# The low part of each expert weight: an accumulating DMA in place of a GpSimd subtraction

## The chip, the cores and the metric

One core of a Trainium2 chip runs the program. The metric is the device time of one execution in microseconds (us). Five engines run side by side, each with its own instruction queue: TensorE (PE, with its weight loads PEld), VectorE (DVE), ScalarE (ACT), GpSimd (POOL) and SyncE (SP). They are held together by semaphores. DMA transfers are issued from the queues of SP, ACT and POOL.

## The reference

The input is 8 sequences of 128 tokens with 256 channels. Three blocks follow one another, each closed by a residual and a layer norm: a recurrent attention block, a second recurrent block against a context, and a mixture of 32 experts of which each token uses 8. Only the last matters here:

```python
logits = x @ router_w.T
rw, sel = jax.lax.top_k(softmax(logits), 8)
rw = rw / jnp.sum(rw, axis=-1, keepdims=True)
# for every expert e, with w_e the token's weight for it (0 where not chosen):
h = jax.nn.silu(x @ wg) * (x @ wu)
acc = acc + h @ wd * w_e[:, None]
```

## The kernel before

Tokens lie along the free axis and channels along the 128 partitions. The first two blocks are computed in four units of 256 tokens. The experts are computed for two halves of 512 tokens, and each half needs the first two blocks of its own units only. So the program has three stages: units 0 and 1 alone (to about 80 us), then the experts of the first half with the rest of units 2 and 3 woven in "beside" them (to about 220 us), then the experts of the second half, almost alone.

**Expert steps.** The weights of all experts are cut into 24 tiles of 128 x 768 float32 (384 KB): gate, up and down parts of 256 columns each. A half runs through all 24 tiles, so there are 48 steps n = 0 to 47. To keep precision with the matrix engine's rounded type (float32r), every float32 operand is split in two: a rounded upper part and the remainder. For a weight tile w that is `whi` (upper) and `wlo` (low). Step n does on PE: six matmuls of the gate part (`up(0, n)`, line 1069: whi by x2h, whi by x2l, wlo by x2h, for two channel halves), six of the down part of step n - 4 (`down`, line 1080), six of the up part (`up(1, n)`). ACT computes the silu of the gate sum (`silu`, line 371), DVE multiplies (`hidden`, 782), POOL (first half) or DVE (second half) multiplies with the router's gates (`weigh`, 240 or 774), ACT rounds the result (`upper_h`, 377) and DVE takes its remainder (`rest_h`, 789).

**How a weight tile comes to be.** SP loads tile w from HBM into one of two buffers, `raw[w % 2]` (`refill`, 191 to 193). ACT rounds it into `whi[w % 8]` (`upper_w`, 365). POOL subtracts, `wlo = raw - whi` (`rest_w`, 226). Both must be done before SP may load tile w + 2 into the same buffer. ACT's program is a fixed order: in step n it has `upper_h(n - 3)`, `silu(n)`, `upper_w(n + 3)`, then the work of the units beside it. POOL's is `rest_w(n + 3)`, then `weigh(n)` in the first half, and `rest_w` alone in the second. SP has the refills in order of w, with a load of the gates (256 KB, line 201) behind every third. PE's `up(0, n)` waits for whi of tile n, and ahead of its wlo matmuls for wlo. A group of 8 slots holds the finished tiles.

The lines that set the order of a tile's work:

```python
RAWS, GATES_KEPT, H_KEPT, HALVED = 2, 3, 4, 2
LAG, AHEAD, EARLY = 4, 3, 4
sp.wait_ge(s["w_hi"], w - RAWS + 1)     # refill(w)
sp.wait_ge(s["w_lo"], w - RAWS + 1)
act.wait_ge(s_raw[w % RAWS], 16 * (w // RAWS + 1))   # upper_w(w)
if EARLY < n + AHEAD < STEPS_ALL:       # POOL's loop over n
    rest_w(n + AHEAD)
```

Of the kernel before, what the change touches and what calls it, by code (L numbers as in the profile page):

```python
# [19 lines left out]
SLOTS = 8  # L20
RAWS, GATES_KEPT, H_KEPT, HALVED = 2, 3, 4, 2
# [12 lines left out]
def build(nc, xT, ctxT, wproj, vecs, routerT, experts, eye, out):  # L34
    f32, f32r = mybir.dt.float32, mybir.dt.float32r
    ALU, ACT, AX = mybir.AluOpType, mybir.ActivationFunctionType, mybir.AxisListType
    ds = bass.ds
    es = ExitStack()
    with es:
        def sb(name, shape, dt=f32):  # L40
            return es.enter_context(nc.sbuf_tensor(name, shape, dt))

        def sem(name):
            return es.enter_context(nc.semaphore(name))
# [35 lines left out]
        for j in range(2):  # L80
            w = Unit()
# [15 lines left out]
        def unit(u):  # L97
            return units[u % 2]
# [17 lines left out]
        raw = [sb(f"raw{i}", [P, 3 * DIM]) for i in range(RAWS)]  # L116
        whi = [sb(f"whi{i}", [P, 3 * DIM], f32r) for i in range(SLOTS)]
        wlo = [sb(f"wlo{i}", [P, 3 * DIM], f32r) for i in range(SLOTS)]
        sg = [sb(f"sg{i}", [P, HT]) for i in range(2)]
        h = [sb(f"h{i}", [P, HT]) for i in range(H_KEPT)]  # L120
        hh = [sb(f"hh{i}", [P, HT], f32r) for i in range(HALVED)]
        hl = [sb(f"hl{i}", [P, HT], f32r) for i in range(HALVED)]


        z3 = dx[:, :, :, :].rearrange("p c b s -> p c (b s)")
        sq3 = rmix[:, :, :, :].rearrange("p c b s -> p c (b s)")
        rows3 = ctx[:, :, :, :].rearrange("p c b s -> p c (b s)")
        r03, vr3 = rows3[:, 0, :], rows3[:, 1, :]
# [11 lines left out]
        def pc(b):  # L140
# [11 lines left out]
            kept_r relu_k e2 e1 e2v num1 den1 rden1 wkv y1 o_proj x1 w_parts ramp ln_boost tables heads e0 ek ekv ee ev  # L152
            p_scan q_scan num2 den2 lnd rd0 gd rdn yn x2 x2h x2l
            logits top shifted ex zsum rz probs best marked chosen csum rcs gate gateT_ps gateT
            w_hi w_lo g u silu h weighed weighed_b hh hl down out z3 mean3 cen3 sq3 var3 lnv3 r03 r0sq3 vr3 rn3
            y3 sums""".split()
        s = {n: sem("s_" + n) for n in names}
        s_z, s_mean, s_cen, s_sq, s_var, s_lnv, s_r0, s_r0sq, s_vr, s_rn = (
            [sem(f"s_{n}{i}") for i in (1, 2)]
            for n in "z mean cen sq var lnv r0 r0sq vr rn".split())  # L160
        s_raw = [sem(f"raw{i}_in") for i in range(RAWS)]
        s_rows = sem("gate_rows_out")
        s_gates = [sem(f"gates_in{i}") for i in range(GATES_KEPT)]

        def need(eng, sm, n):

            if not isinstance(n, int) or n > 0:
                eng.wait_ge(sm, n)

        def wait_weighed(eng, n):  # L170
            eng.wait_ge(s["weighed" if n < TILES else "weighed_b"], n % TILES + 1)
# [4 lines left out]
        @block.sync  # L176
        def _(sp):
            hs = SEQS // 2
            sp.wait_ge(s["pads"], 1)
            for c in range(CH):  # L180
                sp.dma_start(x[:, c, 0:hs, 1:PAD], xT[:, c, 0:hs, :]).then_inc(s_x[0], 16)
            sp.dma_start(wp[:, K_, :, :], wproj[:, K_, :, :]).then_inc(s_wp[0], 16)
            sp.dma_start(wp[:, K_ + 1:, :, :], wproj[:, K_ + 1:, :, :]).then_inc(s_wp[1], 16)
            for c in range(CH):
                sp.dma_start(x[:, c, hs:SEQS, 1:PAD], xT[:, c, hs:SEQS, :]).then_inc(s_x[1], 16)
            sp.dma_start(ctx[:, :, :, :], ctxT).then_inc(s_ctx, 16)
            for w in range(RAWS):
                sp.dma_start(raw[w][:, :], experts[w]).then_inc(s_raw[w], 16)

            def refill(w):  # L190
                sp.wait_ge(s["w_hi"], w - RAWS + 1)
                sp.wait_ge(s["w_lo"], w - RAWS + 1)
                sp.dma_start(raw[w % RAWS][:, :], experts[w % TILES]).then_inc(s_raw[w % RAWS], 16)

            def load_gates(q):
                hf, gr = q // GROUPS, q % GROUPS
                if gr < GATES_KEPT:
                    sp.wait_ge(s_rows, 16 * (hf + 1))
                if q >= GATES_KEPT:
                    wait_weighed(sp, PARTS * (q - GATES_KEPT + 1) - 1)  # L200
                sp.dma_start(gates[:, q % GATES_KEPT, :],
                             gate_rows[hf, EG * gr:EG * (gr + 1), :].unsqueeze(1).to_broadcast([EG, IG, HT])
                             ).then_inc(s_gates[q % GATES_KEPT], 16)

            for w in range(RAWS, STEPS_ALL):
                refill(w)
                if w == EARLY:
                    for q in range(GATES_KEPT):
                        load_gates(q)
                if w % PARTS == PARTS - 1 and w // PARTS >= GATES_KEPT:  # L210
                    load_gates(w // PARTS)
            for k, (a, b) in enumerate(parts3):
                sp.wait_ge(s["y3"], k + 1)
                sp.dma_start(out[:, :, a:b], z3[:, :, a:b]).then_inc(s["out"], 16)
            sp.wait_ge(s["out"], 16 * len(parts3))


        @block.gpsimd
        def _(pool):
            nc.gpsimd.memset(x[:, :, :, 0:1], 0.0).then_inc(s["pads"], 1)  # L220
            for un in units:
                for t_ in (un.ek, un.ekv):
                    nc.gpsimd.memset(t_[:, :, 0:1], 0.0).then_inc(s["pads"], 1)
            def rest_w(w):
                pool.wait_ge(s["w_hi"], w + 1)
                nc.gpsimd.tensor_tensor(wlo[w % SLOTS][:, :], raw[w % RAWS][:, :],  # L226
                                        whi[w % SLOTS][:, :].bitcast(f32),
                                        ALU.subtract).then_inc(s["w_lo"], 1)

            def weigh1(u):  # L230
                un = unit(u)
                pool.wait_ge(s["num1"], SEGS * (u + 1))
                pool.wait_ge(s["rden1"], CH * (u + 1))
                nc.gpsimd.tensor_tensor(un.num1, un.num1, un.den1, ALU.mult).then_inc(s["wkv"], 1)

            def weigh(n):
                q, kept = n // PARTS, h[n % H_KEPT]
                pool.wait_ge(s_gates[q % GATES_KEPT], 16 * (q // GATES_KEPT + 1))
                pool.wait_ge(s["h"], n + 1)
                nc.gpsimd.tensor_tensor(kept[:, :], kept[:, :], gates[:, q % GATES_KEPT, :],  # L240
                                        ALU.mult).then_inc(s["weighed"], 1)


            weigh1(0)
            for w in range(EARLY + 1):
                rest_w(w)
            for n in range(STEPS_ALL):
                if EARLY < n + AHEAD < STEPS_ALL:
                    rest_w(n + AHEAD)
                if n < TILES:  # L250
                    weigh(n)
# [3 lines left out]
        def _(act):  # L255
# [106 lines left out]
            def upper_w(w):  # L362
                act.wait_ge(s_raw[w % RAWS], 16 * (w // RAWS + 1))
                need(act, s["down"], w - SLOTS + 1)
                nc.scalar.activation(whi[w % SLOTS][:, :], raw[w % RAWS][:, :], ACT.Copy).then_inc(s["w_hi"], 1)  # L365

            def silu(n):
                i = n % 2
                act.wait_ge(s["g"], n + 1)
                need(act, s["h"], n - 1)  # L370
                nc.scalar.activation(sg[i][:, :], ps[:, 4 + 2 * i, :], ACT.Silu).then_inc(s["silu"], 1)  # L371
# [20 lines left out]
            silu_r(1)  # L392
            square(0, 0)
            upper_w(0)
            exp_ln()
            first_rstd(0, 0)
# [4 lines left out]
            keep_k(2)  # L401
            first_rden2(0)
            upper_w(1)
            first_rden2(1)
            square(1, 0)
# [7 lines left out]
            exps1(2)  # L413
            upper_x2(1)
            upper_w(2)
            upper_w(3)
            router_exp(0)
# [567 lines left out]
        def _(pe):  # L985
# [72 lines left out]
            def up(which, n):  # L1058
                i, w_, hf = n % 2, n % SLOTS, n // TILES
                if which == 0:  # L1060
                    pe.wait_ge(s["w_hi"], n + 1)
                need(pe, s["silu" if which == 0 else "h"], n - 1)
                parts = [(k, whi, x_) for k in range(CH) for x_ in (x2h, x2l)]
                parts += [(k, wlo, x2h) for k in range(CH)]
                for m, (k, part, x_) in enumerate(parts):
                    a = which * DIM + k * P
                    if part is wlo and which == 0:
                        pe.wait_ge(s["w_lo"], n + 1)
                    last = mm(ps[:, 4 + 2 * i + which, :], part[w_][:, a:a + P],  # L1069
                              x_[:, k, hf * HT:(hf + 1) * HT], start=(m == 0), stop=(m == len(parts) - 1))  # L1070
                last.then_inc(s["g" if which == 0 else "u"], 1)
# [161 lines left out]
```

## Time and profile before

| | us |
|---|---|
| median of 3 runs | 347.79 (347.48 to 349.66) |
| the profiled execution, whole | 348.5 |
| its span (first to last instruction) | 346.6 |

| engine | busy us | share of the span |
|---|---|---|
| PE | 277.4 | 80% |
| PEld | 216.5 | 62% |
| DVE | 240.8 | 69% |
| ACT | 169.1 | 49% |
| POOL | 131.7 | 38% |

The profiled execution is 0.7 us above the median, and 1.9 us of it lie outside the span. Busy shares are averages over stages that have different limits: DVE is near full where the units run beside the experts, PE where the experts run alone. A row of a timeline gives start, duration, engine, line and operation, and in brackets how long the engine sat idle before it and what released it. Rows of the chain of waits are pieces of the path that ended last. Consecutive instructions of an engine can overlap a little at their ends (an ACT copy of 0.84 us is followed by the next after 0.73).

### The profile page before, as it was taken

The numbers are of one execution on the slowest core, as the hardware profiler recorded it, in microseconds if no ns is written. First come the engines' busy times: TensorE is split into PE (matmuls) and PEld (weight loads), VectorE is DVE, ScalarE is ACT, GpSimd is POOL, SyncE is SP. The second block draws the span as 40 slices with busy tenths as digits, with TensorE's granted clock in tenths as the row PEclk, the third lists the DMA queues.
The fourth block names the chain that finished last, engine by engine and source line by source line (L and its number), as shares of the span: only waits on it lengthen the run. The fifth ranks groups of instructions, "written<-read, shape, count | busy, mean of one in ns | idle before, by whom it ended". The sixth has DMA issues, their size and how long they took to land.

```text
span 346.6 us, 3546 instructions
## 1 busy us (share of the span) xinstructions
PE 277.4 (80%) x1126; PEld 216.5 (62%) x1126; DVE 240.8 (69%) x373; ACT 169.1 (49%) x268; POOL 131.7 (38%) x82
## 2 busy tenths in 40 slices
PE   0865744867575987776879989999999999999972
PEld 0653533655464865565658867888877778888751
DVE  6799799789946949999973478244553954444443
ACT  3670731566206767535526962444435844443333
POOL 0010210042028736574866455744433454442000
PEclk9996968896998998999999998999999999999997
DMA  6700101010142221221413233333322343340001
GB/s 187 279 0 1 45 1 47 0 43 2 42 148 90 93 76 45 89 80 45 121 50 120 57 110 100 121 115 106 99 95 89 98 134 103 123 159 23 0 2 61
DMA packets 12930, 27.73 MB, mean 80 GB/s; under 512 B 1328, under 2 KB 4016, under 8 KB 12784
## 3 DMA queue, kind: packets, MB, share of 16 engines
q1 hardware_dynamic: 12384, 27.27, 24.6%
q10 hardware_dynamic: 528, 0.24, 0.3%
q8 instruction: 9, 0.15, 0.2%
q14 instruction: 9, 0.07, 0.1%
HBM read 26.32 MB, written 1.18 MB: 79 GB/s over the span
## 4 chain that ended last, share of the span: by engine, by line
PE 52%; DVE 28%; DMA 6%; issue 6%; ACT 5%; SPq 1%; DVEq 0%; POOL 0%; ACTq 0%; POOLq 0%
PE ps L1069 28%; PE ps L1080 17%; DVE hl L789 4%; DMA raw<-in_experts 3%; DMA x<-in_xT 3%; PE ps L991 2%; DVE slot L697 2%; PE ps L1164 2%; DVE slot L726 2%; PE ps L1032 1%; DVE slot L685 1%; DVE h L782 1%; DVE slot L732 1%; PE ps L1025 1%; DVE slot L703 1%
## 5 line engine op out<-in xcount | busy, mean ns | idle before, releaser
L226 POOL TENSOR_TENSOR wlo<-raw,whi 128x768 fp32r<-128x768 f32 x48 | 94.3, 1965 | 123.6 <-ACT whi L365 119.0
L1069 PE MATMUL ps<-x2h,whi 128*128 128x512 f32 x192 | 81.1, 422 | 7.1 <-issue 2.8
L1069 PE MATMUL ps<-x2l,whi 128*128 128x512 f32 x192 | 77.7, 405 | 0.0
L782 DVE TENSOR_TENSOR h<-ps,sg 128x512 f32<-128x512 f32 x48 | 32.9, 684 | 61.4 <-PE ps L1069 61.4
L371 ACT ACTIVATE sg<-ps 128x512 f32<-128x512 f32 x48 | 28.6, 597 | 70.6 <-PE ps L1069 68.4
L1069 PE MATMUL ps<-x2h,wlo 128*128 128x512 f32 x192 | 61.4, 402 | 0.0
L1080 PE MATMUL ps<-hh,whi 128*128 128x512 f32 x96 | 39.9, 416 | 20.8 <-DVE hl L789 20.8
L240 POOL TENSOR_TENSOR h<-h,gates 128x512 f32<-128x512 f32 x24 | 36.4, 1517 | 37.4 <-DVE h L782 26.0
L1069 PEld LDWEIGHTS ps<-x2h,whi 128*128 128x128 f32 x192 | 37.7, 196 | 17.2 <-issue 3.4
L789 DVE TENSOR_TENSOR hl<-h,hh 128x512 fp32r<-128x512 f32 x48 | 43.4, 906 | 7.1 <-ACT hh L377 7.1
L365 ACT ACTIVATE whi<-raw 128x768 fp32r<-128x768 f32 x48 | 40.0, 836 | 13.9 <-DMA raw<-in_experts 13.9
L1069 PEld LDWEIGHTS ps<-x2l,whi 128*128 128x128 f32 x192 | 37.7, 196 | 8.9 <-issue 0.5
L1069 PEld LDWEIGHTS ps<-x2h,wlo 128*128 128x128 f32 x192 | 36.9, 192 | 9.2
L1080 PE MATMUL ps<-hh,wlo 128*128 128x512 f32 x96 | 38.9, 405 | 0.0
L1080 PE MATMUL ps<-hl,whi 128*128 128x512 f32 x96 | 38.7, 403 | 0.0
L377 ACT ACTIVATE hh<-h 128x512 fp32r<-128x512 f32 x48 | 30.1, 627 | 15.0 <-PE ps L1080 12.2
L1080 PEld LDWEIGHTS ps<-hh,whi 128*128 128x128 f32 x96 | 18.4, 191 | 29.5 <-issue 18.8
L991 PE MATMUL ps<-slot,wp 128*128 128x256 f32 x64 | 18.8, 449 | 16.5 <-DMA wp<-in_wproj 8.5
L991 PEld LDWEIGHTS ps<-slot,wp 128*128 128x128 f32 x64 | 14.0, 226 | 20.3 <-DMA wp<-in_wproj 8.5
L1080 PEld LDWEIGHTS ps<-hh,wlo 128*128 128x128 f32 x96 | 18.7, 195 | 4.7
L1080 PEld LDWEIGHTS ps<-hl,whi 128*128 128x128 f32 x96 | 18.5, 193 | 3.7
L774 DVE TENSOR_TENSOR h<-h,gates 128x512 f32<-128x512 f32 x24 | 17.5, 731 | 2.5
(122 smaller groups left out, 328.5 us busy)
## 6 DMA issues: line engine op xcount, KB each, us to landing
raw<-in_experts SPq DMA_DIRECT2D x48, 384.0 KB, 3.0
gates<-gate_rows SPq DMA_DIRECT2D x16, 256.0 KB
x<-in_xT SPq DMA_DIRECT2D x4, 256.0 KB, 6.0
ctx<-in_ctxT SPq DMA_DIRECT2D x1, 1024.0 KB, 9.9
wp<-in_wproj SPq DMA_DIRECT2D x1, 768.0 KB, 8.0
out<-dx SPq DMA_DIRECT2D x1, 512.0 KB, 6.4
out<-dx SPq DMA_DIRECT2D x2, 256.0 KB, 2.4
wp<-in_wproj SPq DMA_DIRECT2D x1, 256.0 KB, 6.5
```

The costliest lines, as they stand in the source:

```text
L226: nc.gpsimd.tensor_tensor(wlo[w % SLOTS][:, :], raw[w % RAWS][:, :], whi[w % SLOTS][:, :].bitcast(f32), ALU.subtract).then_inc(s["w_lo"], 1)
L240: nc.gpsimd.tensor_tensor(kept[:, :], kept[:, :], gates[:, q % GATES_KEPT, :], ALU.mult).then_inc(s["weighed"], 1)
L365: nc.scalar.activation(whi[w % SLOTS][:, :], raw[w % RAWS][:, :], ACT.Copy).then_inc(s["w_hi"], 1)
L371: nc.scalar.activation(sg[i][:, :], ps[:, 4 + 2 * i, :], ACT.Silu).then_inc(s["silu"], 1)
L377: nc.scalar.activation(hh[i][:, :], h[n % H_KEPT][:, :], ACT.Copy).then_inc(s["hh"], 1)
L697: nc.vector.tensor_tensor_scan(line(un.qst), decays, line(un.ek), 0.0, ALU.mult, ALU.add).then_inc(s["q_scan"], 1)
L774: nc.vector.tensor_tensor(kept[:, :], kept[:, :], gates[:, q % GATES_KEPT, :], ALU.mult).then_inc(s["weighed_b"], 1)
L782: nc.vector.tensor_tensor(h[n % H_KEPT][:, :], ps[:, 5 + 2 * i, :], sg[i][:, :], ALU.mult).then_inc(s["h"], 1)
L789: nc.vector.tensor_tensor(hl[i][:, :], h[n % H_KEPT][:, :], hh[i][:, :].bitcast(f32), ALU.subtract).then_inc(s["hl"], 1)
L991: last = mm(pc(b)[:, mo, :], wp[:, which, k, mo * P:(mo + 1) * P], src(k), start=(k == 0), stop=(k == CH - 1))
L1069: last = mm(ps[:, 4 + 2 * i + which, :], part[w_][:, a:a + P], x_[:, k, hf * HT:(hf + 1) * HT], start=(m == 0), stop=(m == len(parts) - 1))
L1080: last = mm(ps[:, 2 * hf + mo, :], w__[w_][:, a:a + P], h_[i][:, :], start=False, stop=n == STEPS_ALL - 1 and w__ is wlo)
```

## The change

After the upper part, ACT writes a second copy of the raw tile into the low slot with the sign turned, rounded to float32r as the upper part is: `wlo = -round(raw)`. POOL then issues a DMA from its own queue that adds the raw tile to it, SBUF to SBUF, float32 source and float32r destination: `wlo = wlo + raw`. The subtraction on POOL is gone. The one semaphore `w_lo` becomes two, one for each raw buffer, that rise by 16 when the DMA has landed; SP's refill and PE's first wlo matmul of a step wait for those.

```diff
@@ refill(w), SP
                 sp.wait_ge(s["w_hi"], w - RAWS + 1)
-                sp.wait_ge(s["w_lo"], w - RAWS + 1)
+                sp.wait_ge(s_lo[w % RAWS], 16 * (w // RAWS))
                 sp.dma_start(raw[w % RAWS][:, :], experts[w % TILES]).then_inc(s_raw[w % RAWS], 16)
@@ rest_w(w), POOL
-                pool.wait_ge(s["w_hi"], w + 1)
-                nc.gpsimd.tensor_tensor(wlo[w % SLOTS][:, :], raw[w % RAWS][:, :],
-                                        whi[w % SLOTS][:, :].bitcast(f32),
-                                        ALU.subtract).then_inc(s["w_lo"], 1)
+                pool.wait_ge(s["w_neg"], w + 1)
+                nc.gpsimd.dma_start(wlo[w % SLOTS][:, :], raw[w % RAWS][:, :],
+                                    accum_op=ALU.add).then_inc(s_lo[w % RAWS], 16)
@@ upper_w(w), ACT
                 nc.scalar.activation(whi[w % SLOTS][:, :], raw[w % RAWS][:, :], ACT.Copy).then_inc(s["w_hi"], 1)
+                nc.scalar.activation(wlo[w % SLOTS][:, :], raw[w % RAWS][:, :], ACT.Copy,
+                                     scale=-1.0).then_inc(s["w_neg"], 1)
@@ up(which, n), PE
                     if part is wlo and which == 0:
-                        pe.wait_ge(s["w_lo"], n + 1)
+                        pe.wait_ge(s_lo[n % RAWS], 16 * (n // RAWS + 1))
```

ACT's queue late in the second half, two and a half steps of it before the change (lines 371, 365 and 377 are silu, the upper part of a weight, the upper part of h):

```order
L371 ACTIVATE sg<-ps 128x512 [waits s_h,s_g]
L365 ACTIVATE whi<-raw 128x768 [waits s_down,raw0_in]
L377 ACTIVATE hh<-h 128x512 [waits s_down,s_weighed_b]
L371 ACTIVATE sg<-ps 128x512 [waits s_h,s_g]
L365 ACTIVATE whi<-raw 128x768 [waits s_down,raw1_in]
```

and the same queue with the change (two lines down in the file, so 373 and 379 are silu and the upper part of h):

```order
L373 ACTIVATE sg<-ps 128x512 [waits s_h,s_g]
L365 ACTIVATE whi<-raw 128x768 [waits s_down,raw1_in]
L366 ACTIVATE wlo<-raw 128x768
L379 ACTIVATE hh<-h 128x512 [waits s_down,s_weighed_b]
L373 ACTIVATE sg<-ps 128x512 [waits s_h,s_g]
```

One more ACT instruction of the size of the upper copy stands in every step, behind the upper copy and ahead of `upper_h`, and it waits for nothing of its own.

POOL's queue at the start of the expert steps, before and with the change as one piece of the difference (line 240 is `weigh`):

```order
-L226 TENSOR_TENSOR wlo<-raw,whi 128x768 [waits s_w_hi] x5
+L227 DMA wlo<-raw 128x768 [waits s_w_neg] x5
 L240 TENSOR_TENSOR h<-h,gates 128x512 [waits s_h,gates_in0] x2
-L226 TENSOR_TENSOR wlo<-raw,whi 128x768 [waits s_w_hi]
+L227 DMA wlo<-raw 128x768 [waits s_w_neg]
 L240 TENSOR_TENSOR h<-h,gates 128x512 [waits s_h,gates_in0]
```

Each subtraction has become the issue of one DMA at the same place; nothing else moved on POOL, and its `weigh` instructions keep their places.

## Rows read from the trace of the kernel before

**Rows 1.** The page: the span by engine, busy us, share, instructions.
```profile
PE 277.4 (80%) x1126; PEld 216.5 (62%) x1126; DVE 240.8 (69%) x373; ACT 169.1 (49%) x268; POOL 131.7 (38%) x82
```

**Rows 2.** By stretch: us, PE, PEld, DVE, ACT, POOL busy (count), clock, DMA, GB/s.
```profile
104.00:131.00 27.00, 22.06 (x89) 17.83 (x90) 19.64 (x22) 18.85 (x29) 17.14 (x10) 0.94 0.25 83
131.00:164.00 33.00, 24.36 (x97) 18.46 (x96) 32.79 (x32) 18.95 (x26) 20.45 (x11) 0.95 0.21 68
164.00:219.00 55.00, 49.53 (x216) 39.32 (x215) 37.41 (x59) 29.54 (x46) 35.15 (x22) 0.97 0.29 90
280.00:332.00 52.00, 51.01 (x219) 40.84 (x218) 24.62 (x38) 21.08 (x33) 16.65 (x9) 1.00 0.24 79
```

**Rows 3.** The chain of waits in the second half: start us, us, what.
```profile
295.33 1.39 PE ps L1080 x6
296.72 2.80 PE ps L1069 x12
```

**Rows 4.** Timeline of ACT, one step of the second half.
```profile
295.36 0.60 ACT L371 ACTIVATE sg<-ps 128x512 f32<-128x512 f32 x1 [2.11 <-PE ps L1069]
295.86 0.84 ACT L365 ACTIVATE whi<-raw 128x768 fp32r<-128x768 f32 x1
296.82 0.63 ACT L377 ACTIVATE hh<-h 128x512 fp32r<-128x512 f32 x1
299.56 0.60 ACT L371 ACTIVATE sg<-ps 128x512 f32<-128x512 f32 x1 [2.11 <-PE ps L1069]
```

**Rows 5.** Timelines of POOL and of SP's queue, the same step.
```profile
296.77 1.85 POOL L226 TENSOR_TENSOR wlo<-raw,whi 128x768 fp32r<-128x768 f32 x1 [2.35 <-ACT whi L365]
...
298.69 0.33 SPq L193 DMA_DIRECT2D raw<-in_experts  x1
```

**Rows 6.** Timeline of ACT: the upper copies of tiles 5, 26 and 47.
```profile
104.08 0.84 ACT L365 ACTIVATE whi<-raw 128x768 fp32r<-128x768 f32 x1 [11.61 <-DMA raw<-in_experts]
...
219.89 0.84 ACT L365 ACTIVATE whi<-raw 128x768 fp32r<-128x768 f32 x1
...
312.63 0.84 ACT L365 ACTIVATE whi<-raw 128x768 fp32r<-128x768 f32 x1
```

**Rows 7.** Instructions that touch raw: duration ns, landing; DMA queue; waits (us, times, longest).
```profile
L226 POOL TENSOR_TENSOR wlo<-raw,whi x48: 1790/1848/2755, 36.5 to 313.5; 128x768 fp32r<-128x768 f32 x48
DMA to landing us min/median/max: 2.7/3.0/11.4
q1 hardware_dynamic: 12384, 27.27, 24.6%
SPq L192 <- POOL wlo L226: 254.7, 44, 31.0
ACT whi L365 <- DMA raw<-in_experts: 13.9, 2, 11.6
```

**Rows 8.** Timeline of DVE: operations that meet POOL, and one that does not.
```profile
105.47 1.88 DVE L789 TENSOR_TENSOR hl<-h,hh 128x512 fp32r<-128x512 f32 x1 [3.96 <-ACT hh L377]
...
155.29 2.22 DVE L732 TENSOR_TENSOR slot<-slot,slot 128x512 f32<-128x512 f32 x1
...
174.72 0.69 DVE L732 TENSOR_TENSOR slot<-slot,slot 128x512 f32<-128x512 f32 x1
...
211.42 2.31 DVE L789 TENSOR_TENSOR hl<-h,hh 128x512 fp32r<-128x512 f32 x1
```

**Rows 9.** Timeline of ACT at the first expert steps.
```profile
72.95 1.56 ACT L365 ACTIVATE whi<-raw 128x768 fp32r<-128x768 f32 x2
...
82.16 0.84 ACT L365 ACTIVATE whi<-raw 128x768 fp32r<-128x768 f32 x1
82.89 0.83 ACT L279 ACTIVATE rmix<-ps,vec 128x256 f32<-128x256 f32 x2
```

**Rows 10.** By stretch, around a wait of PE for DVE (columns as in rows 2).
```profile
206.80:208.70 1.90, 0.00 (x0) 0.00 (x0) 1.80 (x6) 1.29 (x2) 0.21 (x1) 1.00 0.33 79
...
209.80:213.10 3.30, 3.30 (x9) 2.46 (x8) 3.30 (x3) 0.00 (x0) 3.30 (x2) 0.50 0.00 0
```

More of the change, by code:

```diff
@@ L154, in build @@
             logits top shifted ex zsum rz probs best marked chosen csum rcs gate gateT_ps gateT
-            w_hi w_lo g u silu h weighed weighed_b hh hl down out z3 mean3 cen3 sq3 var3 lnv3 r03 r0sq3 vr3 rn3
+            w_hi w_neg g u silu h weighed weighed_b hh hl down out z3 mean3 cen3 sq3 var3 lnv3 r03 r0sq3 vr3 rn3
             y3 sums""".split()
@@ L161, in build @@
         s_raw = [sem(f"raw{i}_in") for i in range(RAWS)]
+        s_lo = [sem(f"w_lo{i}") for i in range(RAWS)]
         s_rows = sem("gate_rows_out")
```

## Prediction

> **What bounds the kernel now.** I read the page's busy shares first [rows 1]: no engine is full over the whole span, so the stretches must be read apart. The busy times by stretch [rows 2] show two regimes. From 131 to 164 us DVE is busy 32.8 of 33.0 us and PE 24.4: DVE bounds the first half where units 2 and 3 run beside the experts. From 280 to 332 us PE is busy 51.0 of 52.0 us. The chain of waits there is nothing but PE: six down matmuls in 1.39 us and twelve gate and up matmuls in 2.80 us, so 4.19 us a step [rows 3], and ACT's silus stand 299.56 - 295.36 = 4.20 us apart [rows 4].
>
> The third reading is the loop that makes a weight tile, since the change sits in it. In the second half the upper copy starts at 295.86, the subtraction at 296.77, it takes 1.85, and SP issues the next load into that buffer at 298.69 [rows 4, 5]. The load lands 3.0 us after its issue (median) [rows 7]. One turn of a buffer takes 298.69 - 295.86 + 3.0 = 5.8 us; with two buffers there are two steps, 8.4 us, for it. So 2.6 us of slack, and the loop is hidden. SP's refill wait for POOL, 254.7 us in total [rows 7], is that slack and the slot order, and costs nothing today. For sums over a half I use the upper copies of tiles 5, 26 and 47 [rows 6]: 21 steps take 219.89 - 104.08 = 115.8 us in the first half (5.51 a step) and 312.63 - 219.89 = 92.7 us in the second (4.42 a step, since the norm of the first half's output is woven in).
>
> **The change, part by part.**
>
> *The negative copy.* One more ACT copy of the same shape: 0.84 us [rows 6]. In the second half it lies in ACT's idle time: ACT waits 2.11 us for PE ahead of each silu [rows 4], so 1.3 us of cover are left. It costs nothing there by itself, but 0.84 us inside the buffer's turn. In the first half ACT is busy 18.95 of 33 and 29.5 of 55 us [rows 2], also not the bound.
>
> *The subtraction goes.* POOL no longer reads SBUF for 1.85 us a tile. That gives something on DVE, which is slowed when both run: the same L732 takes 2.22 us at 155.29 and 0.69 at 174.72; L789 takes 1.88 at 105.47 and 2.31 at 211.42 [rows 8]. Going through DVE's timeline from 104 to 219 us, 14 operations that lie mostly under a subtraction are longer than the shortest of their kind by 19.9 us together (the first and the last of them are the L789 rows). Eight of these lie between 131 and 175 us, where DVE is the bound, with 12.5 us. Some will meet `weigh` on POOL instead, so I take 10 us as the possible gain of the first half. In the second half PE covers it; I take 0, at best 1 us.
>
> *The accumulating DMA.* Call A the time from POOL's release by the negative copy to the landing of the DMA. No row shows a DMA from POOL's queue, a DMA from SBUF to SBUF or one that adds, so A is bounded from its neighbours. The low bound is that it costs what a load of the same 384 KB costs: 3.0 us [rows 7]. The high bound is three such trips in a row (read, read, write): 9.0 us. Between them I add up. The main queue moved 27.27 MB in 24.6% of the span on 16 engines [rows 7], 85.3 us, so one tile of 0.393 MB takes all engines for 1.23 us; an adding DMA has to fetch two operands, so 3.0 + 1.2 = 4.2. POOL builds the request itself: between SP's issue of 0.33 us [rows 5] and POOL's own 1.85 us over the same tile; I take 1.0, so 5.2. And the engines are shared: when the loop has no slack, the load of one buffer runs while the other buffer's addition runs, and each holds the engines for 1.2 to 2.5 us; I take 0.6 for that. A = 5.8 us, an estimate.
>
> On the two operands: the Trainium skill, Collectives: The Full Stack, section on the bandwidth ceiling, says that a reduce step reads two sources and so runs at about half the rate of a copy, the addition itself being free. By that the middle term is the 4.2 above, which is where I have put it; no trace here shows it yet.
>
> *The buffer's turn.* It becomes upper copy 0.84 + negative copy 0.84 + release of POOL 0.1 + A + release of SP 0.1 (298.69 follows the subtraction's end at 298.62) + load 3.0 = 4.9 + A. With two buffers the steps can't come faster than (4.9 + A)/2. It is hidden while A is under 2 x 4.42 - 4.9 = 3.9 us. Behind it: when a load is late, ACT stands in `upper_w(n + 3)`, its order being fixed, so `upper_h(n - 2)` and `silu(n + 1)` queue behind it, and PE's `up` waits for the silu; there is no way around. With A = 5.8 a turn is 10.7 us and a step 5.35.
>
> *Second half:* 21 x 5.35 = 112.4 against 92.7, **+19.6 us**.
>
> *First half:* the bound from the loop is 112.4; without it the stretch would be 115.8 - 10 = 105.8. The loop decides, and some steps are longer than that for other reasons (table loads, waits on DVE) and can't be made up by two buffers; I add 3.4 us for those, about one stall. So 115.8 against 115.8, **0 us**: the gain on DVE is eaten by the loop.
>
> *The start:* tile 4 uses tile 2's buffer. The upper copy of tile 2 starts at 72.95 and that of tile 4 at 82.16 [rows 9]. Now it may start at 72.95 + 10.7 = 83.65, 1.5 us later, and the negative copy of 0.84 stands ahead of the copy at 82.89 for which PE waits. 2.3 us, less a little overlap: **+2 us**. The stall at 104.08, where tile 5 waits 11.61 us behind the gates' loads [rows 6], only moves by this.
>
> *Sum:* the profiled execution took 348.5. 348.5 + 2 + 0 + 19.6 = 370.1; the median lies 0.7 below the profiled one, so 369.
>
> The same sum, less the 0.7 us, for other values of A, with the first half as the larger of 105.8 + 2 and 21 turns/2 + 3.4:
>
> - A = 3.0: start +0.8, first half -8, second -1: 340
> - A = 4.2: step 4.55, start +1, first half -8, second +2.8: 344
> - A = 5.8: 369
> - A = 7.4: step 6.15, start +4, first half +17, second +36: 405
> - A = 9.0: step 6.95, start +5, first half +34, second +53: 440
>
> One microsecond of A is worth some 20 us above 4.5, because it enters 42 half-turns.
>
> **Rivals.**
>
> *Faster: the DMA stays hidden and DVE gains.* If A is at or below 4.2 us, the loop stays near the PE-bound step of 4.42, and what remains is the relief of DVE between 131 and 175 us: 340 to 344. For it speaks that DVE's slow rows are plain [rows 8] and that A need only be 1.2 us above a plain load. Against it that the request is made by POOL and that something must be read twice. It decides at A = 4.4. [...]
>
> *Much slower: the addition runs at its own slow pace.* Eight rows of 3 KB on each engine, each read, added and written before the next, could cost more than the second read. A of 7.4 to 9 gives 405 to 440; beyond, A of 12 gives a step of 8.4 and about 505. Nothing in the trace speaks for or against it, since nothing adds.
>
> *The clock.* With gaps in every step the granted clock of PE might fall. After a wait of 2 us PE ran at 0.50, the 1.2 GHz level, for 3.3 us [rows 10]. If that happened throughout the second half, PE's own step would be about 8 us and the time 348.5 + 21 x 3.6 - 0.7 = 423. Against it: from 131 to 164 us PE was busy 74% of the time, and the clock was 0.95 [rows 2]; my forecast has 4.19 of 5.35 us, 78%.
>
> *ACT as the bound.* Its step would be about 0.5 + 0.73 + 0.84 + 0.63 = 2.7 of 4.2 us [rows 4]: not reached.
>
> **How the numbers follow.** The forecast, A between 4.6 and 7.4, has 0.60. The faster rival has 0.18. Between the two, A from 4.2 to 4.6, the gain and the loss cancel, 0.08. The slow addition beyond 7.4 has 0.11 and the clock 0.03. Within 1% of the time before (344.3 to 351.3) is about what a measurement can tell from no change; faster by more than that is 0.18, the same 0.08, slower 0.74. The range reaches from 342 (A = 3.9) to 405 (A = 7.4); I leave out about 0.08 below and 0.12 above.
>
> **What would show it.** In the profile of the changed kernel: DMAs on a queue of POOL's with landings near 5.8 us; ACT's upper copies waiting for the load of raw in nearly every step of the second half, where before there were two such waits, 13.9 us in all [rows 7]; steps of 5.3 us there; PE busy near 78% from 230 to 310 us with the clock near 1; DVE's L789 near 0.7 us except where `weigh` runs; the first half neither longer nor shorter by more than 5 us. If the upper copies of the second half still start 4.4 us apart, A is under 3.9 and I am wrong in its size. If the first half is shorter by 8 us, the loop didn't decide there.

## The result, and the profile after

| | before | changed |
|---|---|---|
| median of 4 runs, us | 347.63 (345.13 to 349.66) | 368.86 (365.33 to 371.15) |
| ratio | | 1.058, 95% interval 1.047 to 1.069 |
| the profiled execution, whole | 348.5 | 365.3 |
| its span | 346.6 | 363.5 |

The change makes the kernel 5.8% slower. Ratios leave out the executions that were more than 1.5% slower than the fastest of the same kernel, and the medians keep them, so a ratio can differ a little from the quotient of two medians. The profiled execution of the changed kernel happens to be the fastest of its four, 3.5 us under their median, so sums below are made against 363.5, and the median is some 3 us worse than they say.

The page's busy times, which answer to [rows 1], then the queue that is new, the engines in the chain of waits, and the landings:

```profile
PE 283.2 (78%) x1126; PEld 217.7 (60%) x1126; DVE 223.4 (61%) x373; ACT 200.3 (55%) x316; POOL 76.7 (21%) x82
...
q0 software_dynamic: 6912, 18.88, 29.3%
q1 hardware_dynamic: 12384, 27.27, 24.1%
...
DMA 35%; PE 17%; DVE 14%; issue 14%; ACT 14%; POOL 4%; SPq 1%; ACTq 0%; DVEq 0%; POOLq 0%
DMA wlo<-raw 17%; DMA raw<-in_experts 15%; PE ps L1071 7%; PE ps L1082 5%; ACT wlo L366 4%; DMA x<-in_xT 2%; POOL h L240 2%; ACT whi L365 2%; PE ps L993 2%; DVE hl L791 2%; ACT L382 1%; PE ps L1027 1%; PE ps L1166 1%; ACT hh L379 1%; DVE slot L699 1%
...
raw<-in_experts SPq DMA_DIRECT2D x48, 384.0 KB, 3.5
wlo<-raw POOLq DMA_DIRECT2D x48, 384.0 KB, 4.3
```

POOL lost 55 us of work (of the 77 that are left, 42 go into issuing the adding DMAs), DVE 17; ACT gained 31. The chain is now led by the two DMAs of the weight loop, the adding one (wlo<-raw, 17%) and the load (15%). By stretch (columns as in rows 2):

```profile
104.00:131.00 27.00, 20.11 (x75) 16.16 (x76) 14.62 (x18) 19.36 (x30) 10.82 (x10) 0.79 0.61 134
131.00:164.00 33.00, 30.88 (x130) 23.66 (x128) 31.04 (x37) 27.74 (x40) 14.04 (x12) 1.00 0.63 149
164.00:219.00 55.00, 49.12 (x213) 38.93 (x213) 33.32 (x56) 35.97 (x56) 21.71 (x21) 0.97 0.70 161
280.00:330.00 50.00, 45.18 (x180) 33.69 (x179) 19.68 (x31) 24.40 (x39) 8.60 (x10) 0.97 0.69 155
```

In the second half (last row) PE is no longer full, and the 16 DMA engines are busy 0.69 of the time in place of 0.24 [rows 2]. The waits (us in total, times, longest) show who waits:

```profile
ACT whi L365 <- DMA raw<-in_experts: 94.3, 28, 12.8
DVE hl L791 <- ACT hh L379: 64.3, 25, 8.2
PE ps L1082 <- DVE hl L791: 29.3, 17, 10.1
SPq L193 <- DMA wlo<-raw: 280.1, 44, 35.4
```

ACT's upper copy waits for a load 28 times and 94.3 us, where it was twice and 13.9 us [rows 7]; behind it stand hh, hl and PE's down matmuls. The chain of waits through one turn of a buffer, late in the second half (start us, us, what; short pieces left out):

```profile
294.01 4.17 DMA wlo<-raw
...
298.24 6.01 DMA raw<-in_experts
...
305.03 0.84 ACT wlo L366
305.87 0.28 issue
306.15 5.93 DMA wlo<-raw
```

From one adding DMA to that of the same buffer two tiles later it is 306.15 - 294.01 = 12.1 us, and nothing but the loop is in it; the average turn of the second half, below, is shorter. One of the loads took 6.01 us. Four loads of the second half took over 5 us, this one among them, and each was issued within 2.4 us of a load of the gates, here

```profile
296.34 0.68 SPq L202 DMA_DIRECT2D gates<-gate_rows  x1
```

In the kernel before, with the same gates' loads, no load of the second half took over 4.4 us. So the gates' loads may have a part in the slow ones, beside the adding DMA; no run takes them away.

The upper copies of tiles 5, 26 and 47, which answer to [rows 6], and the last silu:

```profile
104.69 0.84 ACT L365 ACTIVATE whi<-raw 128x768 fp32r<-128x768 f32 x1 [12.82 <-DMA raw<-in_experts]
...
218.37 0.83 ACT L365 ACTIVATE whi<-raw 128x768 fp32r<-128x768 f32 x1
...
332.42 0.85 ACT L365 ACTIVATE whi<-raw 128x768 fp32r<-128x768 f32 x1 [2.73 <-DMA raw<-in_experts]
...
341.35 0.60 ACT L373 ACTIVATE sg<-ps 128x512 f32<-128x512 f32 x1 [3.61 <-PE ps L1071]
```

| stretch | before | after | forecast | measured |
|---|---|---|---|---|
| start, to tile 5 | 104.1 | 104.7 | +2 | +0.6 |
| first half, tiles 5 to 26 | 115.8 | 113.7 | 0 | -2.1 |
| second half, tiles 26 to 47 | 92.7 | 114.05 | +19.6 | +21.3 |
| from tile 47 to the end | 34.0 | 31.1 | none | -2.9 |
| span | 346.6 | 363.5 | +21.6 | +16.9 |

The loss sits where the forecast put it, in the second half: 5.43 us a step, a turn of 10.86.

### The profile page after: what moved, and what is told of

It is laid out like the page before. It is cut to its first block, busy times and chain, and to the rows that moved or that the text cites. A ratio compares the mean times of both kernels' runs of the same rounds, so it can differ in the third digit from the quotient of the medians.

```text
span 363.5 us, 3594 instructions
## 1 busy us (share of the span) xinstructions
PE 283.2 (78%) x1126; PEld 217.7 (60%) x1126; DVE 223.4 (61%) x373; ACT 200.3 (55%) x316; POOL 76.7 (21%) x82
## 3 DMA queue, kind: packets, MB, share of 16 engines
q0 software_dynamic: 6912, 18.88, 29.3%
## 4 chain that ended last, share of the span: by engine, by line
DMA 35%; PE 17%; DVE 14%; issue 14%; ACT 14%; POOL 4%; SPq 1%; ACTq 0%; DVEq 0%; POOLq 0%
DMA wlo<-raw 17%; DMA raw<-in_experts 15%; PE ps L1071 7%; PE ps L1082 5%; ACT wlo L366 4%; DMA x<-in_xT 2%; POOL h L240 2%; ACT whi L365 2%; PE ps L993 2%; DVE hl L791 2%; ACT L382 1%; PE ps L1027 1%; PE ps L1166 1%; ACT hh L379 1%; DVE slot L699 1%
## 5 line engine op out<-in xcount | busy, mean ns | idle before, releaser
L365 ACT ACTIVATE whi<-raw 128x768 fp32r<-128x768 f32 x48 | 40.4, 841 | 94.4 <-DMA raw<-in_experts 94.3
L227 POOL DMA_DIRECT2D wlo<-raw x48 | 41.8, 870 | 215.5 <-ACT wlo L366 215.3
L1071 PE MATMUL ps<-x2h,wlo 128*128 128x512 f32 x192 | 62.6, 408 | 5.1 <-DMA wlo<-raw 5.1
L1082 PE MATMUL ps<-hh,whi 128*128 128x512 f32 x96 | 40.8, 425 | 29.4 <-DVE hl L791 29.3
L366 ACT ACTIVATE wlo<-raw 128x768 fp32r<-128x768 f32 x48 | 39.8, 830 | 0.0
L993 PE MATMUL ps<-slot,wp 128*128 128x256 f32 x64 | 19.9, 469 | 14.2 <-DMA wp<-in_wproj 8.8
L993 PEld LDWEIGHTS ps<-slot,wp 128*128 128x128 f32 x64 | 15.1, 241 | 17.9 <-DMA wp<-in_wproj 8.8
```

The costliest lines, as they stand in the source:

```text
L227: nc.gpsimd.dma_start(wlo[w % SLOTS][:, :], raw[w % RAWS][:, :], accum_op=ALU.add).then_inc(s_lo[w % RAWS], 16)
L366: nc.scalar.activation(wlo[w % SLOTS][:, :], raw[w % RAWS][:, :], ACT.Copy, scale=-1.0).then_inc(s["w_neg"], 1)
L993: last = mm(pc(b)[:, mo, :], wp[:, which, k, mo * P:(mo + 1) * P], src(k), start=(k == 0), stop=(k == CH - 1))
L1082: last = mm(ps[:, 2 * hf + mo, :], w__[w_][:, a:a + P], h_[i][:, :], start=False, stop=n == STEPS_ALL - 1 and w__ is wlo)
```

## The experiments

The theory: a raw buffer's turn (upper copy, negative copy, adding DMA, load), divided by the number of buffers, sets the step. Rivals: the DMA engines are full; ACT's extra copy is the loss; and, for what is gained beside it, that POOL's reads are not what slows DVE. The table has the medians and, from the timelines of each profiled execution, the length of both stretches between the upper copies of tiles 5, 26 and 47.

| run | us | ratio to before | first | second |
|---|---|---|---|---|
| changed kernel | 368.9 | 1.058 (1.047 to 1.069) | 113.7 | 114.0 |
| its turn shared by three buffers | 339.7 | 0.975 (0.967 to 0.983) | 104.4 | 98.3 |
| before, three buffers | 350.3 | 1.007 (1.003 to 1.012) | 117.5 | 92.7 |
| negative copy first | 359.8 | 1.033 (1.025 to 1.042) | 111.9 | 112.7 |
| plain copy, no addition | 343.5 | 0.987 (0.980 to 0.995) | 105.4 | 102.0 |
| three buffers and POOL reads | 356.4 | 1.022 (1.015 to 1.029) | 117.5 | 99.7 |
| three buffers and POOL writes | 338.0 | 0.969 (0.961 to 0.976) | 100.3 | 99.2 |
| before, with the negative copy | 352.5 | 1.012 (1.004 to 1.021) | 117.3 | 93.1 |
| three buffers, negative copy first | 337.1 | 0.968 (0.962 to 0.975) | 102.0 | 96.1 |
| half-sized addition | 346.1 | 0.994 (0.989 to 0.998) | 107.2 | 101.4 |
| half-sized load | 347.9 | 1.002 (0.997 to 1.006) | 108.2 | 107.4 |

### Three buffers

```diff
-RAWS, GATES_KEPT, H_KEPT, HALVED = 2, 3, 4, 2
+RAWS, GATES_KEPT, H_KEPT, HALVED = 3, 3, 4, 2
```

> The changed kernel with three raw buffers in place of two. The theory: the loss is the turn of a buffer (upper copy, negative copy, adding DMA, load), two steps of which it must fit into. Changed, the upper copies of tiles 5 and 7 stand 9.6 us apart, those of 42 and 44 11.3. Divided by three buffers that is 3.2 to 3.8 us a step, under PE's 4.19, so the loop is hidden again: the second half's 21 steps go back from 114 us to some 93, the first half shows the relief of DVE (about 106 in place of 113.7), and the time is 340 us (336 to 346). Rival, the DMA engines are the limit (their share is 0.7 in the second half against 0.24 to 0.37 before): no buffer helps, 360 us or more. Rival, the extra ACT copy is the loss: 360 or more too.

339.7 us, in the theory's range: one more buffer takes back the whole loss and 7 us more (346.4 is the median of before beside it). The page's queues and the waits of this run:

```profile
q0 software_dynamic: 6912, 18.88, 31.2%
q1 hardware_dynamic: 12384, 27.27, 26.2%
...
ACT whi L365 <- DMA raw<-in_experts: 29.7, 8, 12.5
```

The same bytes pass in less time, so the engines were not full. ACT waits for a load 8 times, not 28. The second half is 98.3, not 92.7: with the engines this busy some turns still exceed three steps. The DMAs themselves are slower than with two buffers (means over the 21 tiles of the second half: 6.3 us in place of 4.8 for the adding DMA, 4.6 in place of 3.8 for the load), but now three steps are there to cover a turn. And the extra copy on ACT is there as before, so it isn't the loss either.

The control is the same edit in the kernel before:

> The kernel before with three raw buffers: the control for the run above. The theory: its loop had 2.6 us of slack in the second half, so nothing is gained there; in the first half two loads were waited for (13.9 us in all, of which 11.6 behind the gates' loads, which a buffer doesn't move, and 2.3 at tile 7, which it does). 346 us, 343 to 348. The difference to the run above is then what the removal of the subtraction from POOL is worth once the loop is hidden: 4 to 8 us. Rival, two buffers limited the kernel before as well: 335 us or less.

350.3 us, 0.7% slower and above my range. The second half is 92.7 as before, to the tenth: two buffers did not limit it. The first half is 1.7 us longer; PE's granted clock was 0.93 there:

```profile
104.00:220.00 116.00, 99.64 (x401) 78.03 (x400) 86.43 (x109) 67.12 (x100) 70.98 (x41) 0.93 0.25 79
```

Before it was 0.94 to 0.97 over the same time [rows 2]. Why the clock differs I did not test. With three buffers on both sides the change is worth 350.3 - 339.7 = 10.6 us of gain, more than the 4 to 8 that I expected; against the kernel before as it stands, with its two buffers, it is 6.7 us.

### The turn made shorter

```diff
-                nc.scalar.activation(whi[w % SLOTS][:, :], raw[w % RAWS][:, :], ACT.Copy).then_inc(s["w_hi"], 1)
                 nc.scalar.activation(wlo[w % SLOTS][:, :], raw[w % RAWS][:, :], ACT.Copy,
                                      scale=-1.0).then_inc(s["w_neg"], 1)
+                nc.scalar.activation(whi[w % SLOTS][:, :], raw[w % RAWS][:, :], ACT.Copy).then_inc(s["w_hi"], 1)
```

> The changed kernel with the two ACT copies in the other order: the negative copy first, then the upper one. The work is the same. The theory: POOL is released 0.74 us sooner, the upper copy then runs beside the adding DMA, and the turn is 0.74 us shorter, 0.37 a step. Over 42 steps at most 15.5 us; some steps have other limits, so 357 us (352 to 362). Rivals, DMA engines or ACT's busy time as the limit: the work is the same, so 366 to 370.

359.8 us, 9.1 less, for the same work in another order: both rivals (366 to 370) fall. Of the 15.5 us at most, 9 came. The landings of the second half say where some of the rest went (issues from 220 to 310 us, KB, median us to landing; the changed kernel first, then this run):

```profile
wlo<-raw POOLq DMA_DIRECT2D x17, 384.0 KB, 4.3
raw<-in_experts SPq DMA_DIRECT2D x17, 384.0 KB, 3.3
```

```profile
raw<-in_experts SPq DMA_DIRECT2D x18, 384.0 KB, 3.7
wlo<-raw POOLq DMA_DIRECT2D x17, 384.0 KB, 5.0
```

Both DMAs became slower, the loads by 0.4 us and the adding DMAs by 0.7. These are medians; the means over the 21 tiles of the second half went from 3.8 to 3.9 and from 4.8 to 5.2. My reading is that a shorter turn packs them closer and they get into each other's way; this pair alone doesn't prove it. The turn is no fixed sum. The profiled executions are 4.6 us apart and the medians 9.1, so how much was given back I can't say to better than some microseconds.

### What the adding DMA costs

```diff
-                nc.gpsimd.dma_start(wlo[w % SLOTS][:, :], raw[w % RAWS][:, :],
-                                    accum_op=ALU.add).then_inc(s_lo[w % RAWS], 16)
+                nc.gpsimd.dma_start(wlo[w % SLOTS][:, :], raw[w % RAWS][:, :]
+                                    ).then_inc(s_lo[w % RAWS], 16)
```

> The changed kernel with the DMA on POOL's queue as a plain copy of the raw tile into the low slot, without the addition (so the low part is the whole weight and the output is another one; all instructions, waits and sizes are the same). It prices the addition. From the end of the negative copy to the landing the adding DMA takes 4.19 us where nothing else moves. The second-read theory: the copy needs 1.2 us less of the engines, so about 3.0 to 3.3 us, the turn is 1.0 us shorter and the engines less shared; 350 us (345 to 356). Rival, the addition is free and the 4.19 us are the queue's own fixed cost: 4.1 us or more, 366 to 370.

343.5 us, 25 less, a little below my range of 345 to 356. Early on, where no other transfer runs, the landings of tiles 0 and 1 in the changed kernel and here are, in this order (issues from 36 to 60 us):

```profile
wlo<-raw POOLq DMA_DIRECT2D x2, 384.0 KB, 4.0
```

```profile
wlo<-raw POOLq DMA_DIRECT2D x2, 384.0 KB, 2.7
```

The addition costs 1.3 us alone. Part of it is on POOL, whose issue is longer with the addition. Tile 1 in the changed kernel, then here:

```profile
52.74 0.87 POOL L227 DMA_DIRECT2D wlo<-raw  x1 [13.17 <-ACT wlo L366]
```

```profile
52.51 0.54 POOL L227 DMA_DIRECT2D wlo<-raw  x1 [13.74 <-ACT wlo L366]
```

So about 0.3 of the 1.3 us is the issue and 1.0 the transfer. In the traces of this tile the first packet starts 1.44 us after the beginning of the issue with the addition and 1.11 without, and from there to the end of the last packet it is 2.15 and 1.16 us. On the engines it is the doubling that one expects of two reads: this run's queue row is

```profile
q0 software_dynamic: 6912, 18.88, 16.4%
```

16.4% of 341.1 us over 48 tiles is 1.17 us each, against 29.3% of 363.5, 2.22 us, with the addition.

Then each of the two DMAs at half its size:

```diff
-                nc.gpsimd.dma_start(wlo[w % SLOTS][:, :], raw[w % RAWS][:, :],
+                nc.gpsimd.dma_start(wlo[w % SLOTS][:, 0:384], raw[w % RAWS][:, 0:384],
```

> The changed kernel with an adding DMA of half the size: 384 of the 768 columns of a tile (the other half of the low part stays the negative copy, so the output is another one). It prices a byte of the addition and the sharing. The engines were busy 2.2 us for an adding DMA of the whole tile (29.3% of 363.5 us over 48), so half takes 1.1 us less alone, and a load beside it waits less: the turn of 10.9 us in the second half falls by 1.1 (own) to 1.8 us (with sharing), to 9.1 to 9.8, a step of 4.6 to 4.9, and the second half from 114 to 97 to 103 us. 350 us (344 to 356), near the plain copy's 343.5. Rival, the queue's fixed cost rules and size does little: 362 or more.

```diff
-                sp.dma_start(raw[w % RAWS][:, :], experts[w % TILES]).then_inc(s_raw[w % RAWS], 16)
+                sp.dma_start(raw[w % RAWS][:, 0:384], experts[w % TILES][:, 0:384]).then_inc(s_raw[w % RAWS], 16)
```

> The changed kernel with a load of half the size into raw from tile 2 on (the other half keeps old weights, so the output is another one); the adding DMA is whole. A load of the whole tile takes the engines 1.2 us, so its own time falls by 0.6 us. The sharing theory: the adding DMA beside it also gets faster, by up to 0.6 us, so the turn falls by 0.6 to 1.2 us, a step by 0.3 to 0.6, and 42 steps by 12 to 25 us at most, of which some go to steps with other limits: 354 us (347 to 360). Rival, no sharing: only the load's own 0.6 us, which is 0.3 a step, 358 to 362; and the landing of the adding DMA stays at 4.9 us in the second half.

346.1 and 347.9 us, both within the first theory's range. The half-sized addition lands alone in

```profile
wlo<-raw POOLq DMA_DIRECT2D x2, 192.0 KB, 3.0
```

so of the 4.0 us some 2.0 go with the size and 2.0 do not. The half-sized load was to tell whether the two DMAs slow each other. By the medians it saves 21 us, more than its own 0.6 us could on two buffers (0.3 x 42 = 12.6 us at most). But between tiles 5 and 47 the two profiled executions differ by 5.5 + 6.7 = 12.2 us only, just the load's own; 3.3 us of their 17 lie ahead of tile 5, where loads hardly matter. The adding DMA's median in the second half went from 4.3 to

```profile
wlo<-raw POOLq DMA_DIRECT2D x19, 384.0 KB, 4.2
```

and the mean of its 21 there from 4.8 to 4.55. So a smaller load made the adding DMA faster by 0.1 to 0.25 us, and whether any of the gain in time comes from that, this pair doesn't show. That the DMAs are slower in company than alone is read from the landings: 4.0 us alone, 5.93 and 6.16 in the chain of the changed kernel, and 6.3 on the mean with three buffers.

### What POOL's reads cost DVE

Behind each adding DMA of the three-buffer kernel, from tile 2 on (ahead of the first stands a wait for the two constant tiles, left out here):

```diff
+                    for i in range(3):
+                        need(pool, s["spared"], 3 * (w - 2) + i)
+                        nc.gpsimd.tensor_tensor(spare[:, :, :], age[:, :, :], boost[:, :, :],
+                                                ALU.mult).then_inc(s["spared"], 1)
```

> The changed kernel with three buffers (339.7 us), and behind each adding DMA from tile 2 on three idle multiplications of 128 x 256 on POOL that read two constant tiles in SBUF and write a spare one, about 1.9 us together, as long as the subtraction that the change took away. The relief theory: the kernel with three buffers beats the kernel before with three buffers (350.3) because DVE no longer meets a POOL that reads; with the reads back DVE's L791 and its kind are slowed again and the time is 347 us (344 to 352). Rival, the gain lies elsewhere (POOL's part in the loop, the tail): 338 to 342.

and, in the second of the pair, with six turns in place of three and

```diff
+                        nc.gpsimd.memset(spare[:, :, :], 0.0).then_inc(s["spared"], 1)
```

> The same, with six memsets of 128 x 256 on the spare tile in place of the three multiplications: POOL is busy behind each DMA, but reads nothing. The relief theory says reads, not mere work on POOL: 338 to 342 us, with DVE's times as without them. Rival, POOL being late for its weigh (it stands behind the added work in the first half) is what costs: 345 us or more, as the run with the reads.

The reads cost 356.4 - 339.7 = 16.7 us, the writes nothing (338.0). POOL's added work and DVE's hl in the two runs, reads first (busy us, mean ns of one | idle before):

```profile
L236 POOL TENSOR_TENSOR spare<-age,boost 128x256 f32<-128x256 f32 x138 | 134.7, 976 | 7.2
...
L800 DVE TENSOR_TENSOR hl<-h,hh 128x512 fp32r<-128x512 f32 x48 | 62.3, 1300 | 10.5 <-ACT hh L388 10.5
```

```profile
L234 POOL MEMSET spare<- 128x256 f32 x276 | 100.7, 365 | 13.2
...
L797 DVE TENSOR_TENSOR hl<-h,hh 128x512 fp32r<-128x512 f32 x48 | 36.1, 753 | 18.0 <-ACT hh L385 16.6 <-PE ps L1088 1.2
```

POOL was busy 101 us with writes and DVE's hl took 753 ns; with reads it took 1300. POOL's added work was 2.2 us a tile with writes and 2.9 with reads, so the two are not quite equal in length; but 2.2 us of lateness for `weigh` cost nothing, and DVE's own instruction is longer only with reads. It is POOL's reading that costs. The reads came out dearer than meant (2.9 us a tile, not 1.9), hence 356 where I expected 344 to 352. Most of it, 13 us, is in the first half (104.4 to 117.5), where DVE bounds.

In the changed kernel as it stands the relief was only partly real. I compared each DVE operation between 104 and 219 us with the shortest of its kind. Before, 14 that met a subtraction were 19.9 us longer together and 12 that met `weigh` 11.2. After, 16 are longer by 21.7 us, all at a `weigh`; the first and the last of them:

```profile
106.82 2.48 DVE L791 TENSOR_TENSOR hl<-h,hh 128x512 fp32r<-128x512 f32 x1 [8.17 <-ACT hh L379]
...
218.03 2.50 DVE L791 TENSOR_TENSOR hl<-h,hh 128x512 fp32r<-128x512 f32 x1 [3.43 <-ACT hh L379]
```

The gain is 31.1 - 21.7 = 9.4 us, and `weigh` took back 10.5 us, a little over half of the 19.9 that the subtraction gave up.

### The ACT copy alone

The kernel before, with the negative copy put in and overwritten by the subtraction, which waits for it:

```diff
                 nc.scalar.activation(whi[w % SLOTS][:, :], raw[w % RAWS][:, :], ACT.Copy).then_inc(s["w_hi"], 1)
+                nc.scalar.activation(wlo[w % SLOTS][:, :], raw[w % RAWS][:, :], ACT.Copy,
+                                     scale=-1.0).then_inc(s["w_neg"], 1)
@@ rest_w, POOL
-                pool.wait_ge(s["w_hi"], w + 1)
+                pool.wait_ge(s["w_neg"], w + 1)
```

> The kernel before with the negative copy added on ACT, into the low slot, ahead of POOL's subtraction that then overwrites it: the change's ACT part alone. Its turn becomes 5.8 + 0.74 = 6.5 us, still under two steps of 4.19, and ACT's wait of 2.1 us a step covers 0.84. The cover theory: the second half is unchanged; in the first half and at the start a few copies lie on the chain: +1 to +4 us, 349 (346 to 351). Rival, ACT's 40 us more are a good part of the loss: 355 or more.

352.5 us: 1.2% slower (0.4 to 2.1), about 4 us and just above my range. The second half is 93.1, not 92.7, so there the copy is covered; the start (to tile 5) and the first half are longer by 1.5 and 1.4 us. The subtraction also starts a copy later in this run, so the 4 us are those of the copy and of this delay together.

### The best of both

> The changed kernel with three buffers and the negative copy first. The turn theory: with three buffers the loop is nearly hidden (ACT still waits for a load 8 times, 29.7 us), so 0.74 us less a turn gives little: 338.5 us (336 to 341). Rival, the turn still limits with three buffers: 330 to 334.

The two edits above together give 337.1 us, 3.2% faster than the kernel before (2.5 to 3.8) and the lowest median of all. From the three-buffer kernel with the copies in the old order (339.7) it is 2.6 us, but the intervals overlap (0.962 to 0.975 and 0.967 to 0.983), the profiled executions are 1.4 us apart, and the run with POOL's writes stands at 0.969 with the old order. So a gain from the order isn't shown with three buffers. That agrees with what was expected: the turn matters little once three buffers share it.

## Why the prediction was right

**The bound and the place: right.** The second half was to turn from PE-bound to loop-bound. It did: ACT waits for raw in 15 of its 21 steps, the chain is mostly the loop, and a third buffer removes most of it. 21 steps took 114.05 us where 112.4 was forecast.

One sign that was named did not come. PE was to be busy near 78% of the time from 230 to 310 us, and it was 90%:

```profile
230.00:310.00 80.00, 72.14 (x289) 55.87 (x289) 35.40 (x51) 42.41 (x65) 12.86 (x15) 0.96 0.71 164
```

The forecast was the 18 matmuls of a step alone, 4.19 of 5.35 us, which makes 269 matmuls in 80 us. There were 289, the norm's among them, and each took 0.250 us where it was 4.19 / 18 = 0.233, in part since the clock was 0.96. The lost time is still the loop's, since the third buffer gives 15.7 us of it back (114.0 to 98.3); what the longer matmuls had in it is not told apart.

**The adding DMA: the total nearly right, its terms not.** I had the turn as 0.84 + 0.84 + 0.1 + 5.8 + 0.1 + 3.0 = 10.7 us; it was 10.86 on average. Inside:

- The second read was taken as 1.2 us. The addition measured 1.3 (4.0 against 2.7 for the plain copy), of which about 1.0 is the transfer. The rule of the Trainium skill that I weighed (Collectives: The Full Stack, section on the bandwidth ceiling: two sources read, half the rate) holds here, 2.22 against 1.17 us of the engines.
- Of the 1.0 us for POOL building the request, on top of a load's 3.0, little is there. The plain copy of the same bytes from this queue lands in 2.7 us, sooner than a load from HBM; what the addition puts on POOL's issue is 0.3 us (0.87 against 0.54). POOL's release by the negative copy was slower, 0.28 us in place of 0.1 (the row "305.87 0.28 issue"). So alone A is 4.3 us with the release in it, where I had 0.1 + 5.2.
- The sharing was taken as 0.6 and is nearer 2 us a turn: the steps of a turn alone add up to 0.74 + 0.83 + 0.28 + 4.0 + 0.1 + 3.0 = 8.95 us, and 10.86 was measured. The means over the 21 tiles of the second half are 4.8 us for the adding DMA and 3.8 for the load, so 0.8 + 0.8 = 1.6 us of the difference is slower DMAs; the other 0.3 is waits that I have not told apart, such as for ACT at its other work. It falls on both DMAs; I had it on the adding one alone. In the loop A was 5.1 us with the release in it, where I had 0.1 + 5.8, and the load 3.8, where I had 3.0.

The errors, -1.0 us on A alone, -0.1 on the two copies (1.57 in place of 1.68) and +1.3 on the sharing, nearly cancelled. That the median of 368.9 meets the forecast of 369 is therefore partly luck, since 1 us of A was worth 20 us; the profiled execution is 5 us below the sum.

**The first half: right in kind.** 0 was forecast from a gain on DVE (10 us) eaten by the loop; -2.1 was measured, with 9.4 us of relief. With the loop out of the way the relief shows, 104.4 against 117.5 us in the three-buffer pair; the prediction's sum for this stretch without the loop was 105.8. The low end of the range, 342 for A = 3.9, is 1 us too high by the prediction's own sum (348.5 + 1 - 8 + 0 - 0.7); nothing hangs on it. PE was busy 30.9 of 33 us from 131 to 164 us, where it had been 24.4 [rows 2].

**The start: too dear.** +2 was forecast with A = 5.8; alone A is 4.3, and tile 4's upper copy starts at 82.40, not 83.65:

```profile
82.40 0.84 ACT L365 ACTIVATE whi<-raw 128x768 fp32r<-128x768 f32 x1 [2.22 <-DMA raw<-in_experts]
```

**The ACT copy: costed at nothing, costs something.** "It costs nothing there by itself" holds for the second half (+0.3). In the first half I named ACT's busy share as the reason and did not price it; alone, with the subtraction later by it, it is about 4 us over the whole kernel.

**The end: a term that was missing.** A loop-bound kernel runs with a smaller lead, which is the time from a tile's preparation to its use: the upper copy of tile 47 comes 341.35 - 332.42 = 8.9 us ahead of the last silu. In the kernel before it stood 12.1 us ahead, at 312.63 [rows 6], with the last silu here:

```profile
324.72 0.60 ACT L371 ACTIVATE sg<-ps 128x512 f32<-128x512 f32 x1 [2.11 <-PE ps L1069]
```

Those 3.2 us are the -2.9 of the last stretch: the lead that is used up once is not paid at the end.

**The rivals.** The faster one would have needed A at or below 4.2. Alone it is 4.3, and the turn alone, 8.95 us, is a step of 4.48, near the 4.42 of PE; the sharing decided against it. The Trainium skill, DMA: Bandwidth & Descriptors, section on the anatomy of one DMA from GpSimd, fits such a DMA as 2.0 us plus the bytes at 436 GB/s, an estimate of 2.9 us here. It fits the plain copy, 2.7 us, and not the adding one, 4.0. The plain copy gives 343.5 us, within the 340 to 344 of that rival. The slow addition did not come. The clock stayed at 0.97 late in the second half (280 to 330 us), with PE busy 45.2 of 50 us.

## What to carry to other kernels

Before handing work from an engine to a DMA, write down the turn of the buffer that it holds, not the engine's saved time: here 1.85 us of POOL became some 4.3 us and more, in a loop with 2.6 us of slack for each of two buffers. When a transfer enters such a loop, count a buffer more with it: the same change costs 5.8% with two buffers and gains 2.5% (1.7 to 3.3) with three. And price each transfer of a loop at the load that all of them put on the engines together: alone they fitted nearly, packed they did not.

## What was not expected of the hardware

- A DVE operation that starts while POOL issues a DMA with a `weigh` right behind it is held for both: 2.48 us at 106.82, 2.50 at 218.03, for an operation whose median is 0.69. POOL in this run:

```profile
106.57 0.88 POOL L227 DMA_DIRECT2D wlo<-raw  x1 [6.67 <-ACT wlo L366]
...
107.17 1.57 POOL L240 TENSOR_TENSOR h<-h,gates 128x512 f32<-128x512 f32 x1
```

  Where only the issue overlaps, no DVE operation of this trace was longer by as much as 0.15 us. What holds DVE from 106.82, before the `weigh` is on record at 107.17, stays open.
- POOL's memsets, 101 us of them, left DVE alone, and its multiplications did not: it is POOL's reading that slows DVE, not POOL's being busy.
- An adding DMA's time varies with its company from 4.0 us alone to 6.2 (280.45 to 286.61 in the chain of waits), and a load's from 3.0 to 6.0.

```profile
280.45 6.16 DMA wlo<-raw
```
